# A graph network on one core: seven groups of nodes sorted in place of eight

**Profiler page.** How to read it: one execution, slowest core, us unless ns; L and a number is a source line. 1 busy time by engine, 2 the same in 40 slices (tenths; PEclk the granted TensorE clock), 3 DMA queues, 4 the chain that set the end, 5 groups by cost and what they waited for, 6 DMA issues and landing times.

```text
span 7553.0 us, 114605 instructions
## 1 busy us (share of the span) xinstructions
PE 5779.7 (77%) x41557; PEld 3267.3 (43%) x41597; DVE 4158.4 (55%) x13543; ACT 2409.0 (32%) x4351; POOL 3389.5 (45%) x3435
## 2 busy tenths in 40 slices
PE   6897888888777777777777786777777666677777
PEld 4554656556433333333333333444444333344445
DVE  5766978679633343333344112656666555555656
ACT  4775777765100000000001111333333333333333
POOL 4224534350254444445445554444444444454442
PEclk8998999899888888888888887888888888788887
DMA  4322244332455555556556663111111111111111
GB/s 184 157 93 95 100 140 146 128 111 87 165 180 185 180 178 175 182 188 191 168 182 196 206 210 107 31 28 29 31 29 30 29 28 29 29 31 30 29 28 31
DMA packets 464432, 826.74 MB, mean 109 GB/s; under 512 B 193418, under 2 KB 296492, under 8 KB 457164
## 3 DMA queue, kind: packets, MB, share of 16 engines
q1 hardware_dynamic: 343806, 721.98, 28.5%
q0 software_dynamic: 105520, 71.71, 4.9%
q10 hardware_dynamic: 14541, 25.66, 1.2%
HBM read 613.93 MB, written 205.06 MB: 108 GB/s over the span
## 4 chain that ended last, share of the span: by engine, by line
PE 25%; another core or an unknown queue 17%; issue 7%; DVE 4%; ACT 4%; ACTq 0%; POOLq 0%; DMA 0%; DVEq 0%; SPq 0%
PE banks L2584 11%; PE banks L2745 4%; PE banks L2725 3%; PE banks L2732 2%; DVE tmp L1998 1%; PE banks L2705 1%; ACT rows_f L2278 1%; DVE rows_f L2005 1%; ACT rows_f L2253 1%; ACT rows_f L2288 1%; PE banks L2566 1%; PE banks L2522 1%; PE banks L2547 1%; PE banks L2672 0%
## 5 line engine op out<-in xcount | busy, mean ns | idle before, releaser
L1300 POOL DMA_INDIRECT rows_f<-table,src_key x1355 | 1338.1, 987 | 1450.6 <-DVE rows_f L1977 1086.3
L1265 POOL DMA_INDIRECT sorted_recs<-onehot,rows x1280 | 1234.5, 964 | 1278.9 <-DMA onehot<-edge_recs_dram 779.6
L2221 ACT ACTIVATE wide<-banks 128x784 fp8e4<-128x784 f32 x1563 | 1209.5, 824 | 536.6 <-PE banks L2496 355.5
L2584 PE MATMUL banks<-wide,rows_f 128*128 128x512 fp8e4 (+1 forms) x4900 | 1281.0, 405 | 113.3 <-issue 108.6
L2745 PE MATMUL banks<-tmp,rows_f 128*128 128x512 f16 x2646 | 791.9, 450 | 439.0 <-issue 293.1
L1748 DVE SCALAR_TENSOR_TENSOR onehot<-banks,onehot 128x98 f16<-128x98 f32 (+2 forms) x1065 | 291.4, 274 | 976.8 <-remote 440.3
L2459 PE MATMUL banks<-wide,onehot 128*128 128x392 fp8e4 x3125 | 810.7, 340 | 7.1 <-issue 6.7
L2496 PE MATMUL banks<-rows_f 128*128 128x196 f16 (+2 forms) x4455 | 693.4, 271 | 144.2 <-ACT wide L2221 55.1
L1998 DVE TENSOR_SCALAR tmp<-iota_win,rows 128x512 f16<-128x512 f16 x2646 | 776.8, 364 | 0.0
L2584 PEld LDWEIGHTS banks<-wide,rows_f 128*128 128x128 f16 x4900 | 467.6, 104 | 582.5 <-issue 266.1
L1210 POOL DMA_INDIRECT sorted_recs<-tmp x440 | 562.7, 1279 | 294.7 <-DMA tmp<-edge_recs_dram 133.4
(11 more groups left out here) (387 smaller groups left out, 8693.2 us busy)
## 6 DMA issues: line engine op xcount, KB each, us to landing
wide<-counts SPq DMA_DIRECT2D x504, 896.0 KB
counts<-wide SPq DMA_DIRECT2D x49, 3136.0 KB
sorted_recs<-rows SPq DMA_DIRECT2D x37, 639.0 KB
rows_f<-table,src_key POOLq DMA_INDIRECT x1355
sorted_recs<-onehot,rows POOLq DMA_INDIRECT x1280
rows_f<-sorted_recs SPq DMA_DIRECT2D x216, 72.0 KB
agg_a<-attr_dram ACTq DMA_DIRECT2D x50, 250.0 KB
agg_b<-attr_dram ACTq DMA_DIRECT2D x50, 250.0 KB
```

What stands on the lines that cost most here:

```text
L1265: G.indirect_dma_start(out=sorted_recs[:, :], out_offset=bass.IndirectOffsetOnAxis(ap=keys_of(t, t + 1).bitcast(I32), axis=0), in_=taken[g ...
L1300: G.indirect_dma_start(out=g_rows[:, n % ROW_RING, k, :], out_offset=None, in_=table32[:, :], in_offset=bass.IndirectOffsetOnAxis(ap=src_k ...
L2221: A.activation(win_counts[o.half % 2][:, :, d0:d0 + o.quads * QUAD].rearrange("p b (q c) -> p b q c", c=QUAD), counted, ACT.Copy, scale=UN ...
L2584: last = M(acc_d[m % 2].rearrange("p (h d) -> p h d", h=2)[:, 0:h, :], layer_rows[n][:, block, :], pieces[:, PLACE[k], 0:h, c * HALF:(c + ...
```

**Starting point.**

- median of 3 runs: 7534.42 us
- lowest and highest: 7510.03 and 7562.23 us
- the profiled execution's own time: 7554.88 us
- its span: 7553.0 us
- TensorE busy: 5779.7 us (77%)
- VectorE busy: 4158.4 us (55%)
- ScalarE busy: 2409.0 us (32%)
- GpSimd busy: 3389.5 us (45%)
- granted TensorE clock, mean: 0.858
- TensorE busy, 4800 to 5400 us (edge loop): 450.34 us
- VectorE busy, 4800 to 5400 us (edge loop): 370.63 us

**Computes.**

```python
x = layernorm(x + L0(x, src, dst))
x = layernorm(x + L1(x, src, dst, edge_attr))

def L0(x, src, dst):                       # three times, W is 64 x 64
    h = x * out_norm[:, None]
    agg = segment_sum(h[src], dst) * in_norm[:, None]
    x = elu(agg @ W + b)

def L1(x, src, dst, edge_attr):            # once, edge_attr is 400000 x 16
    msg = relu(x[src] + edge_attr @ W_edge.T + b_edge)
    h = (x + segment_sum(msg, dst)) @ W1.T + b1
    return relu(batchnorm(h)) @ W2.T + b2
```

**Change tried.** Seven windows are sorted in place of eight, so the sorted chunks are 344 in place of 369, and the gathered units 293 in place of 271. Of the sorted tiles 320 are ranked in the counting, in place of 440, and 1,370 in the dense layers as before; the 80 rounds of the counting come with every fourth lot in place of 110 with every third. The first row numbers of the dense layers' ranking are built from half-precision rows (a count of tiles times 128) in place of single-precision ones, and the four streams wait for their banks one by one. SyncE loads the records of the first tiles earlier in its turn.

```diff
-SORTED = 8
+SORTED = 7
...
-EARLY = 440
+EARLY = 320
...
-EARLY_LOT, ROUND_EVERY = 40, 3
+EARLY_LOT, ROUND_EVERY = 40, 4
...
-        base_row = hid_row[0:1, SLOTS // 2:SLOTS // 2 + 2 * RANK_COLS].rearrange("o (s c) -> o s c", s=2)
+        base_row = hid_row[0:1, SLOTS // 2:SLOTS // 2 + 3 * RANK_COLS // 2].bitcast(F16).rearrange("o (s c) -> o s c", s=3)
+        base_tile = hid_row[0:1, SLOTS // 2 + 3 * RANK_COLS // 2:SLOTS // 2 + 3 * RANK_COLS // 2 + P].bitcast(F16).rearrange("o (s c) -> o s c", s=2)
+        assert BLOCKS % 2 == 0 and BUCKET_ROW[RANK_SLOTS] <= 4096 * P
...
+                for g in range(EARLY_TAKES):
+                    if EARLY_TAKE_TURN[g] == n:
+                        take_early(g)
                 done += sum(o.half == half for o in OCTETS)
...
                 if n:
                     store_in_row(n - 1)
-                for g in range(EARLY_TAKES):
-                    if EARLY_TAKE_TURN[g] == n:
-                        take_early(g)
...
-                    G.iota(base_row[:, 0, cells], [[tiles * P, cells.stop - cells.start]], base=BUCKET_ROW[w], channel_multiplier=0, **exact)
-                    last = G.memset(base_row[:, 1, cells], tiles * P / 2)
+                    G.iota(base_row[:, 0, cells], [[tiles, cells.stop - cells.start]], base=0, channel_multiplier=0, **exact)
+                    G.memset(base_row[:, 1, cells], tiles)
+                    G.memset(base_row[:, 2, cells], BUCKET_ROW[w] // P)
+                for s in range(2):
+                    last = G.memset(base_tile[:, s, :], P / (1 + s))
...
             def rank_begin():
                 pe.wait_ge(s_base, BASE0 + 2)
-                pe.wait_ge(s_y0, 1)
                 pe.wait_ge(s_eread, ROUNDS + 1)
-                for s in range(STREAMS):
-                    M(rank_ps[s], ones_f[:, :], base_row[:, 0, :], start=True, stop=True, skip_group_check=True)
-                    for half in range((s + 1) // 2):
-                        M(rank_ps[s], ones_f[:, :], base_row[:, 1, :], start=False, stop=True, skip_group_check=True)
+                for s in (0, 2, 3, 1):
+                    if s == 3:
+                        pe.wait_ge(s_inrow, HALVES)
+                    if s == 1:
+                        pe.wait_ge(s_flagin, 1)
+                    M(rank_ps[s], base_tile[:, 0, :], base_row[:, 0, :], start=True, stop=True, skip_group_check=True)
+                    M(rank_ps[s], base_tile[:, 0, :], base_row[:, 2, :], start=False, stop=True, skip_group_check=True)
+                    if s:
+                        M(rank_ps[s], base_tile[:, 0 if s == 3 else 1, :], base_row[:, 1, :], start=False, stop=True, skip_group_check=True)
                     M(rank_ps[s][:, 0:BLOCKS], ones_f[:, :], early_change[:, s * BLOCKS:(s + 1) * BLOCKS], start=False, stop=True, skip_group_check=True)
```

**Outcome.** Faster: a run takes 1.9% less time than it did.

The kernel with the change takes 7,385.19 us in the median (7,362.18 to 7,415.68, ten runs), the kernel before 7,522.57 us (7,500.96 to 7,562.65, ten runs). The ratio is 0.9814, with a 95% interval of 0.979 to 0.9839: about 137 us fewer, and 121 to 158 by the interval. The predicted 7,395 us came out, but by luck: two of its three terms did not, as the stages show.

What follows compares the result with a forecast made beforehand. The prediction held that waits between engines, with no engine full, set the edge loop's pace, where the change mostly acts. Savings of 110 (loop) + 21 (counting) + 8 (first row numbers) = 139 us gave 7,395 us, range 7,275 to 7,510.

Steps and rivals of the forecast that it cites:

- The edge loop: Edge loop: 25 steps fewer save 193 us at an unchanged pace; 110 us taken, as longer rows of unit steps come.
- the difference between a stretch of four steps and one of three, 6.4 us: Edge loop: 30.2 us with three units against 23.9 with two; one more step with a unit adds 6.4 us.
- the pace of 7.7 us a step: Edge loop: mean step over seven profiled steps, set by waits between engines; 369 steps take about 2,840 us.
- units ride almost free: Edge loop: a further step with a unit adds 6.4 us, under the 7.7 mean, so units hide in a step's waits.
- The rival: Edge loop: each further unit in a row costs 10.4 us, giving about 7,665 us; slower by over 1% had chance 0.05.
- The counting: Counting: 30 of 110 rounds go, 1.4 us of VectorE each, 42 us; half counted for waits on TensorE, 21 us.
- The first row numbers: Behind a 6.7 us wait before the dense layers: most of the single-precision products now fit into it, saving about 8 us.
- The dense layers: Dense layers: rankings inside them stay 1,370, so nothing was expected there.

Runs made afterwards that it cites:

- after: The kernel with the whole change, against the kernel before: 7,385.19 us in the median, ratio 0.9814.

**Why the time came out, and which terms did not.**

The forecast was 7,395 us, in a range of 7,275 to 7,510, against 7,385 measured, but two of its terms were wrong in opposite directions and cancelled. That the sum came out is luck.

**The edge loop: forecast 110 us, measured about 36.** The forecast took the difference between a stretch of four steps and one of three, 6.4 us, and the pace of 7.7 us a step, for a sign that units ride almost free. That difference is the price of a whole step with a unit, from a single pair of stretches, and no step without a unit was priced beside it. Over the whole loop a step without a unit takes 5.1 to 5.4 us in the mean and one with a unit 8.5 to 8.6, so a unit costs about 3 us; the 25 steps that went were in effect cheap ones, while 22 others became dear ones. Four profiles with seven windows (after, the two with its order or spacing undone, and the one with small stores) have loops of 2,773 to 2,799 us, 2,789 in the mean; four with eight windows on chips of like speed have 2,806 to 2,837, 2,825 in the mean. One pair of profiles on a faster chip differs by 16 us. The rival, in which each further unit in a row costs the longest step seen, 10.4 us, was wrong as well: with rows of six units in place of three, a step with a unit grew only from 8.49 to 8.60 us.

**The counting: forecast 21 us, measured 115 in the profiles.** The main cause of the measured outcome is here: GpSimd issues 320 scattered stores of sorted records there in place of 440, in wider spaced rounds, and they hold up the other engines less. The 115 us are rather the upper end: in a profile of the kernel before with only the order of loads on SyncE changed, which left the time as it was, the counting ended at 1,913.7 us, 83 us later than with the whole change. The forecast priced the 30 ranking rounds that went (four tiles each) by their work on VectorE, 42 us, and halved it. With every store of the counting made to write one record in place of 128, the kernel before ended its counting at 1,732.1 us and the changed one at 1,720.6, so the rounds' own work is some 12 us. With full stores they ended at 1,945.8 and 1,830.7. The remaining 103.6 us of the 115.1 are the price of the scattered stores: 440 of them cost the counting 213.7 us, 320 wider spaced ones 110.1 (by the medians of the same four kernels about 211 and 121). ScalarE's waits without a named releaser fell from 154.6 to 53.3 us, and to 1 us or none where the stores were small. The forecast counted no store at all; GpSimd, which issues them, was busy only 45% of the span.

How the 103.6 us divide between fewer stores and wider spacing is not settled. Making only the last 120 of the 440 stores small, in the old rounds, gave 26 us (8 to 42), with the counting 72 us shorter in a pair of profiles that overstates it; giving the changed kernel its old spacing back ended the counting 28 us later in one profile, with a time that can't be told from that of the change. Why ScalarE stops beside a row of stores is open too. It waits for a counter that only TensorE's products raise, and in the kernel before the last such product had ended, by its record, 1.5 to 11 us before each of the 35 waits did; what holds the signal, or the product, back isn't shown. The records are 72 bytes each; the Trainium skill, "DMA: Bandwidth & Descriptors", Specifications, says that transfers under 512 B make the DMA engine read, modify and write; no run here changed the size of a record, so that is not shown to be the reason. The Trainium skill, "SBUF — State Buffer", SBUF: two separate sides, says that "A DMA cannot be slowed by a compute op, and vice versa"; by that rule the ports of the memory would not explain a ScalarE that stands for 10 us during a row of stores, and the trace, in which ScalarE stood at a counter and worked on nothing, neither bears this out nor refutes it.

**That the tiles can be spared is the work of the seventh window.** With the counting of the changed kernel but still eight windows, the counting ended at 1,831.9 us just as early, but the dense layers then ranked 1,490 tiles, took 249 us more, and the kernel was 1.8% slower than before. With seven windows and nothing else it was 1.5% faster; there the dense layers ranked 1,250 tiles and took 83 us less than in another run on that chip with 1,370. Sorting 120 tiles fewer pays in either stage; the change took it in the counting. The earlier loads on SyncE gave nothing (ratio 0.9989, 0.9967 to 1.0011, alone).

**The first row numbers: forecast 8 us, measured 15.** All of their products, not most, moved into the wait before the dense layers' first product, where TensorE had stood idle for 6.7 us; those in half precision take 0.36 us each, where two took 1.97 us, and the stage fell from 22.1 to 6.9 us. **The dense layers: forecast none, measured +2.7 us.** Both came out in kind, the first at twice its size.

**What to carry to other kernels.**

A total that comes out says little about its terms: compare stage by stage, by the first and last start of a few lines. Price an added or dropped unit of work from all the stretches of its kind, not from two. And where an engine pauses for a releaser that the trace doesn't name, read in the program which counter it waits for and who raises it, and look at what the DMA queues do just then: replacing the suspect transfers by one-row ones priced them in one run, at 196 us of the whole time, which no group of rows had shown.

**What the runs showed that was not expected.**

- A row of scattered stores from GpSimd (128 records of 72 bytes each, 1.28 us to issue in the mean of 440) goes along with pauses of up to 12.5 us on ScalarE, which waits there for the signal of a TensorE product that had ended up to 11 us before by its record; on average one store cost the counting 0.49 us at 440 (213.7 / 440) and 0.34 us at 320 wider spaced ones (110.1 / 320), by single profiles.
- The same kernel before took 7,314 us on one chip and 7,509 and 7,527 us on two others, 2.7 to 2.9% apart, more than the whole effect; only times from one chip could be compared.
